# Softmax squares written by ScalarE, and one sum for two y events

## The diff under test

For softmaxes 1 to 4 VectorE no longer clears the overlapping part of the square, writes the scaled band and folds the part beyond its end back. It computes total x 0.01 and its reciprocal; ScalarE then writes the folded part and the band as two copies with that scale (`fill_square`, one slot after the reciprocal, or after the last exponentials). `expd` and `scores` become two halves of one buffer. Softmax 0 stays on VectorE, with the added small operation. And `y_sum` runs once for two y events of 16 samples, over both halves of `ytmp`.

```diff
@@ -125,10 +125,11 @@
         w_lo = sb("w_lo", [128, 128], f32r)
         ident = sb("ident", [128, 128])
         attn_b_sb = sb("attn_b_sb", [128, 1])
-        scores = sb("scores", [128, PAIRS])
-        expd = sb("expd", [128, PAIRS])
+        soft = sb("soft", [128, 2 * PAIRS])
+        expd, scores = soft[:, 0:PAIRS], soft[:, PAIRS:2 * PAIRS]
         neg_max = sb("neg_max", [128, 1])
         total = sb("total", [128, 1])
+        per_cent = sb("per_cent", [128, 1])
         inv_total = sb("inv_total", [128, 1])
         square = sb("square", [128, WIDE * FIELDS])
         yrows = sb("yrows", [STACKED, 2 * YSTACKS, DIM])
@@ -184,8 +185,8 @@
         s_sc_out = sem("s_sc_out")
         s_max = sem("s_max")
         s_exp = sem("s_exp")
+        s_total = sem("s_total")
         s_inv = sem("s_inv")
-        s_clear = sem("s_clear")
         s_band = sem("s_band")
         s_fold0 = sem("s_fold0")
         s_square = sem("s_square")
@@ -450,23 +451,20 @@
                 row, at = YROWS * j, YEVENTS * t + j
                 dve.wait_ge(s_y, at + 1)
 
-                wait(dve, s_z, at - 1)
+                wait(dve, s_z, at - at % 2)
                 nc.vector.tensor_tensor(ytmp[:, at % 2, :].rearrange("p (b h i) -> p b h i", h=2, i=SIDE), lower(t, row),
                                         pp[:, AUX, :].rearrange("p (b h i) -> p b h i", h=2, i=SIDE),
                                         ALU.mult).then_inc(s_ymul, 1)
 
             def y_sum(t, j):
 
-                row, at = YROWS * j, YEVENTS * t + j
+
+                n = j % 2 + 1
+                at, row = YEVENTS * t + j, TILE * t + YROWS * (j - j % 2)
                 dve.wait_ge(s_ymul, at + 1)
-                nc.vector.tensor_reduce(zT[:, TILE * t + row:TILE * t + row + YROWS],
-                                        ytmp[:, at % 2, :].rearrange("p (b i) -> p b i", i=LOWER),
-                                        axis=AX, op=ALU.add).then_inc(s_z, 1)
-
-            half = FIELDS - SHIFTS
-            wrapped = AP(tensor=square, offset=half * FIELDS,
-                         ap=[[WIDE * FIELDS, 128], [FIELDS, SHIFTS], [1, SHIFTS]])
-            beyond = AP(tensor=square, offset=SQUARE + half, ap=[[WIDE * FIELDS, 128], [1, SHIFTS], [FIELDS, SHIFTS]])
+                nc.vector.tensor_reduce(zT[:, row:row + n * YROWS],
+                                        ytmp[:, 0:n, :].rearrange("p h (b i) -> p (h b) i", i=LOWER),
+                                        axis=AX, op=ALU.add).then_inc(s_z, n)
 
             def softmax_max(u):
                 if u < TILES:
@@ -477,26 +475,20 @@
                     dve.wait_ge(s_scores, ALL // 2)
                     nc.vector.tensor_reduce(neg_max[:, :], pp[:, SCX:SCX + 2, 0:PAIRS // 2], axis=mybir.AxisListType.XY,
                                             op=ALU.max, negate=True).then_inc(s_max, 1)
+
+            def scaled(dst, pairs):
+                return nc.vector.tensor_scalar(dst, pairs, inv_total[:, 0:1], None, ALU.mult)
+
+            def softmax_scale(u):
+
+                dve.wait_ge(s_exp, u + 1)
+                wait(dve, s_square, u)
+                nc.vector.tensor_scalar(per_cent[:, :], total[:, :], 0.01, None, ALU.mult).then_inc(s_total, 1)
+                dve.wait_ge(s_total, u + 1)
+                nc.vector.reciprocal(inv_total[:, :], per_cent[:, :]).then_inc(s_inv, 1)
                 if u > 0:
-                    dve.wait_ge(s_square_out, 16 * u)
-                    nc.vector.memset(wrapped, 0.0).then_inc(s_clear, 1)
-
-            def scaled(dst, pairs):
-                return nc.vector.tensor_scalar(dst, pairs, inv_total[:, 0:1], 100.0, ALU.mult, ALU.mult)
-
-            def softmax_scale(u):
-
-                dve.wait_ge(s_exp, u + 1)
-                nc.vector.reciprocal(inv_total[:, :], total[:, :]).then_inc(s_inv, 1)
+                    return
                 dve.wait_ge(s_inv, u + 1)
-                if u > 0:
-                    dve.wait_ge(s_clear, u)
-                    band = AP(tensor=square, offset=FIELDS,
-                              ap=[[WIDE * FIELDS, 128], [FIELDS, SHIFTS], [FIELDS + 1, FIELDS]])
-                    scaled(band, expd[:, :].rearrange("p (s i) -> p s i", i=FIELDS)).then_inc(s_band, 1)
-                    dve.wait_ge(s_band, u + 1)
-                    nc.vector.tensor_tensor(wrapped, wrapped, beyond, ALU.add).then_inc(s_square, 1)
-                    return
 
                 lane = [4 * DIM, 128]
                 for h, e in enumerate(ring0):
@@ -537,7 +529,7 @@
                     softmax_max(t)
                 if t == TILES - 1 and k == CUT + 4:
                     softmax_scale(t)
-                if k - 1 in Y_SLOTS[t]:
+                if k - 1 in Y_SLOTS[t] and y_event(t, k - 1)[1] % 2 == 1:
                     y_sum(*y_event(t, k - 1))
                 if n + 1 < ALL:
                     low_part(n + 1)
@@ -673,7 +665,7 @@
             def scores_out(u):
                 tiles, part = (u + 1, 0) if u < TILES - 1 else (TILES - 1, CUT) if u == TILES - 1 else (TILES, 0)
                 act.wait_ge(s_scores, (QUADS * tiles + part) // 2)
-                wait(act, s_exp, u)
+                wait(act, s_square, u)
                 if u == 0:
                     first = PAIRS - RINGED.pairs
                     nc.scalar.activation(scores[:, 0:first], pp[:, SCX, 0:first], ACT.Copy)
@@ -691,6 +683,23 @@
                 else:
                     nc.scalar.activation(expd[:, :].rearrange("p (c n) -> p c n", c=2), pp[:, SCX:SCX + 2, 0:PAIRS // 2],
                                          ACT.Exp, bias=neg_max[:, 0:1], accum_out=total[:, 0:1]).then_inc(s_exp, 1)
+
+            half = FIELDS - SHIFTS
+            wrapped = AP(tensor=square, offset=half * FIELDS,
+                         ap=[[WIDE * FIELDS, 128], [FIELDS, SHIFTS], [1, SHIFTS]])
+            ring_end = AP(tensor=soft, offset=(SHIFTS - 1) * FIELDS + half,
+                          ap=[[2 * PAIRS, 128], [1 - FIELDS, SHIFTS], [FIELDS, SHIFTS]])
+            band = AP(tensor=square, offset=FIELDS, ap=[[WIDE * FIELDS, 128], [FIELDS, SHIFTS], [FIELDS + 1, FIELDS]])
+
+            def fill_square(u):
+
+
+                act.wait_ge(s_inv, u + 1)
+                act.wait_ge(s_square_out, 16 * u)
+                nc.scalar.activation(wrapped, ring_end, ACT.Copy, scale=inv_total[:, 0:1]).then_inc(s_band, 1)
+                act.wait_ge(s_band, u + 1)
+                nc.scalar.activation(band, expd[:, :].rearrange("p (s i) -> p s i", i=FIELDS), ACT.Copy,
+                                     scale=inv_total[:, 0:1]).then_inc(s_square, 1)
 
             high_part(0)
             relu_x(0)
@@ -703,10 +712,14 @@
                     scores_out(t - 1)
                 if t > 0 and k == 3:
                     exponentials(t - 1)
+                if t > 1 and k == 5:
+                    fill_square(t - 1)
                 if t == TILES - 1 and k == CUT + 1:
                     scores_out(t)
                 if t == TILES - 1 and k == CUT + 3:
                     exponentials(t)
+                if t == TILES - 1 and k == CUT + 5:
+                    fill_square(t)
                 for q in range(2, STRIPS):
                     if n == 2 * strip_begin(q):
                         make_diag(q)
@@ -727,6 +740,7 @@
                 relu_y(n)
             act.wait_ge(s_mlpload, 80)
             exponentials(TILES)
+            fill_square(TILES)
 
             def hidden1(c0, n, m, bank):
                 nc.scalar.activation(h1[:, m * BATCH + c0:m * BATCH + c0 + n], pp[:, bank, 0:n], ACT.Relu,
```

More of the change, by code:

```diff
@@ L479, in softmax_max @@
                                             op=ALU.max, negate=True).then_inc(s_max, 1)
-                if u > 0:
-                    dve.wait_ge(s_square_out, 16 * u)
-                    nc.vector.memset(wrapped, 0.0).then_inc(s_clear, 1)
             def scaled(dst, pairs):
-                return nc.vector.tensor_scalar(dst, pairs, inv_total[:, 0:1], 100.0, ALU.mult, ALU.mult)
+                return nc.vector.tensor_scalar(dst, pairs, inv_total[:, 0:1], None, ALU.mult)
             def softmax_scale(u):
                 dve.wait_ge(s_exp, u + 1)
-                nc.vector.reciprocal(inv_total[:, :], total[:, :]).then_inc(s_inv, 1)
-                dve.wait_ge(s_inv, u + 1)
-                if u > 0:
-                    dve.wait_ge(s_clear, u)
-                    band = AP(tensor=square, offset=FIELDS,
-                              ap=[[WIDE * FIELDS, 128], [FIELDS, SHIFTS], [FIELDS + 1, FIELDS]])
-                    scaled(band, expd[:, :].rearrange("p (s i) -> p s i", i=FIELDS)).then_inc(s_band, 1)
-                    dve.wait_ge(s_band, u + 1)
-                    nc.vector.tensor_tensor(wrapped, wrapped, beyond, ALU.add).then_inc(s_square, 1)
-                    return
+                wait(dve, s_square, u)
+                nc.vector.tensor_scalar(per_cent[:, :], total[:, :], 0.01, None, ALU.mult).then_inc(s_total, 1)
```

(5 more changed lines are left out.)

## The program it belongs to

```python
def attention(gnn_feature, x, attn_W, attn_b):          # x: 512 x 33 x 128
    row, col = np.triu_indices(33, k=1)
    inner = x[:, row] * x[:, col]                       # 528 pairs
    fm = relu(einsum('bpd,ad->bpa', inner, attn_W) + attn_b)
    scores = einsum('ba,bpa->bp', gnn_feature, fm)
    attn = softmax(scores, axis=1)
    attn_output = einsum('bp,bpd->bd', attn, inner) * 100.0
    return concatenate([gnn_feature, attn_output], axis=1)
z = attention(r_gnn_feature, e, attn_W, attn_b)
h = concatenate([z, r_gnn_feature], axis=1)
h = maximum(h @ W_top1 + b_top1, 0.0)
h = maximum(h @ W_top2 + b_top2, 0.0)
y = h @ W_top3
```

## Baseline

| what | before |
|---|---|
| time, median of 3 runs | 628.2 us |
| time of the profiled execution | 628.15 us |
| its span in the profile | 626.3 us |
| TensorE matmul busy | 601.2 us (96%) |
| VectorE busy | 570.2 us (91%) |
| ScalarE busy | 515.8 us (82%) |
| TensorE's waits for a product (L411) | 4.3 us in 4 waits |
| chain that ended last, by engine | PE 71%, issue 13%, DVE 12%, ACT 1% |

### Its profile

How to read it: one execution, slowest core, us unless ns; L and a number is a source line. 1 busy time by engine, 2 the same in 40 slices (tenths; PEclk the granted TensorE clock), 3 DMA queues, 4 the chain that set the end, 5 groups by cost and what they waited for, 6 DMA issues and landing times.

```text
span 626.3 us, 11735 instructions
## 1 busy us (share of the span) xinstructions
PE 601.2 (96%) x4689; PEld 436.5 (70%) x4689; DVE 570.2 (91%) x364; ACT 515.8 (82%) x621; POOL 229.4 (37%) x143
## 2 busy tenths in 40 slices
PE   2599999999999999999999999999999999999998
PEld 1267888877776777777766777777766777765765
DVE  4299999999999999999999999999999999999943
ACT  2389999999898988978899889978898878788641
POOL 6785788856888558888000000000000000000000
PEclk9989999999999999999999999999999999999999
DMA  2113111131113332121302000010002511002200
GB/s 63 50 30 121 58 36 30 36 116 59 35 31 110 104 116 65 38 71 30 140 2 77 22 22 23 22 43 1 2 0 77 157 43 43 22 2 86 63 37 13
DMA packets 44234, 32.81 MB, mean 52 GB/s; under 512 B 22867, under 2 KB 40534, under 8 KB 43670
## 3 DMA queue, kind: packets, MB, share of 16 engines
q1 hardware_dynamic: 39382, 15.03, 9.4%
q0 software_dynamic: 4800, 17.05, 8.2%
HBM read 20.98 MB, written 11.08 MB: 51 GB/s over the span
## 4 chain that ended last, share of the span: by engine, by line
PE 71%; issue 13%; DVE 12%; POOL 2%; ACT 1%; DMA 1%; DVEq 0%; ACTq 0%
PE pp L811 31%; PE pp L796 17%; PE pp L842 14%; DVE low L437 8%; PE pp L852 3%; POOL rows L353 2%; DVE prod L411 2%; PE pp L762 2%; PE pp L885 1%; PE pp L901 1%; DVE zT L462 1%; ACT fm L658 1%; ACT high L650 0%; PE pp L911 0%; PE pp L770 0%
## 5 line engine op out<-in xcount | busy, mean ns | idle before, releaser
L658 ACT ACTIVATE fm<-pp,attn_b_sb 128x512 f32<-128x512 f32 (+6 forms) x384 | 311.0, 852 | 70.8 <-PE pp L811 48.2
L411 DVE TENSOR_TENSOR prod<-emb 128x2112 f32<-128x2112 f32 (+2 forms) x128 | 301.7, 2358 | 29.8 <-ACT emb L596 18.6
L437 DVE TENSOR_TENSOR low<-prod,high 128x1536 fp32r<-128x1536 f32 (+1 forms) x128 | 220.0, 1719 | 5.0 <-ACT high L650 4.0
L369 POOL DMA_INDIRECT rows<-in_tbl_dram,ids_sb x99 | 181.9, 1837 | 51.9 <-issue 29.0
L650 ACT ACTIVATE high<-prod 128x1536 fp32r<-128x1536 f32 (+1 forms) x128 | 188.4, 1472 | 2.7 <-DVE prod L411 2.7
L811 PE MATMUL pp<-high,w_hi 128*128 128x512 f32 (+1 forms) x384 | 170.8, 445 | 0.0
L796 PE MATMUL pp<-prod,wT 128*128 128x288 f32 (+3 forms) x512 | 161.0, 437 | 5.5 <-DVE prod L411 4.3
L811 PE MATMUL pp<-low,w_hi 128*128 128x512 f32 (+1 forms) x384 | 149.7, 390 | 0.3 <-DVE low L437 0.3
L811 PE MATMUL pp<-high,w_lo 128*128 128x512 f32 (+1 forms) x384 | 148.9, 388 | 0.0
L796 PEld LDWEIGHTS pp<-prod,wT 128*128 128x128 f32 x512 | 91.6, 190 | 54.2 <-issue 27.3
L842 PE MATMUL pp<-fm,diag 128*32 128x264 f32 (+2 forms) x2560 | 127.8, 344 | 0.1
(11 more groups left out here) (81 smaller groups left out, 162.2 us busy)
## 6 DMA issues: line engine op xcount, KB each, us to landing
rows_scratch<-rows POOLq DMA_DIRECT2D x4, 2048.0 KB, 7.6
yrows<-rows_scratch SPq DMA_DIRECT2D x29, 256.0 KB
rows<-in_tbl_dram,ids_sb POOLq DMA_INDIRECT x132, 2.9
square_scratch<-square SPq DMA_DIRECT2D x4, 528.0 KB, 2.7
ymat<-square_scratch SPq DMA_DIRECT2D x116, 16.0 KB
rows<-in_W_top_dram SPq DMA_DIRECT2D x1, 768.0 KB, 5.7
emb<-rows_scratch SPq DMA_DIRECT2D x1, 768.0 KB, 8.9
square_scratch<-ytmp SPq DMA_DIRECT2D x1, 512.0 KB, 2.8
```

Of the source, the lines that this page charges most:

```text
L369: pool.indirect_dma_start(out=rows[:, f, :], out_offset=None, in_=tables[f], in_offset=bass.IndirectOffsetOnAxis(ap=ids_sb[:, t, f:f + 1], ...
L411: return nc.vector.tensor_tensor(o, a, b, ALU.mult)
L437: nc.vector.tensor_tensor(low[:, s, 0:YBANKS * sh.ycols].rearrange("p (c g i) -> p c g i", c=YBANKS, g=sh.rows), split_pairs(n), high[:, s ...
L658: return nc.scalar.activation(dst, src, ACT.Relu, bias=attn_b_sb[:, 0:1])
```

## A guess before measuring

TensorE and VectorE were taken as both almost full, with VectorE setting the chain around the softmax slots. 628.2 - 2.2 (softmaxes) - 0.2 (joined sums) + 0.2 (softmax 0) = 626.0 us; predicted 626.1, range 624.8 to 627.6.

## Measured

The kernel needs nearly the same time, 0.5% more.

The kernel after takes 631.09 us (median of 6 runs, 630.16 to 631.75), the kernel before 628.17 us: a ratio of 1.005 with a 95% interval of 1.0039 to 1.006. It is 2.9 us slower, where 626.1 us was forecast.

A forecast was written before the change was run, and what follows sets the result against it.

The forecast's parts named there:

- VectorE's relief: In three softmaxes inside the loop, 1.34 us net off VectorE each returns 0.9, 0.4 and 0.9 us, together 2.2 us.
- The copies: On ScalarE, two added copies take about 1.1 us, in a slot where it idles 0.3 to 0.5 us.
- relu_y and the first MLP relu: ScalarE's relus after the copies: relu_y some 0.6 us later, the MLP relu waiting in the last softmax, both in time.
- The way to be slower that was named: Strided copies at twice the estimate: late relu_y stalls TensorE about 1 us per softmax beyond savings, 630 us; slower: 0.05.
- The joined sum: VectorE's two y sums made one: saves under 0.1 us a pair, mostly under a full TensorE; 0.2 us in all.
- The extra operation of softmax 0: On VectorE in softmax 0, one added small operation may cost 0.2 us.
- The last softmax: There ScalarE's two copies take about as long as VectorE's scale and fold did: no change.

## Looking back

### Why the prediction was wrong

The main cause of the slowdown from 628.2 to 631.1 us: the square of softmax 3, the one that covers the first 80 samples of the last tile inside the loop, is finished 3.4 us later than before, and the first y event that uses it, in slot 27 of that tile, waits for it. The square goes from ScalarE to DRAM and comes back as the matrices that TensorE multiplies the embedding rows with. In the profiled execution, the slowest of six, TensorE stood 2.71 us for them and then ran part of the next slots at half clock, and this place lost 4.35 us in all. Over all executions, two runs show what the lateness is worth. With the first two of those events fed from another tile's matrices, loaded earlier, and everything else as in the change, the kernel took 627.1 us, 4.0 us less than the change; with only the two copies of softmax 3 put back on VectorE one slot earlier it took 627.4 us, 3.65 us less. In the kernel before, with nothing changed but that store held back as long, the time rose by 0.9 us to 629.05 us. So the late store is needed for the loss, and its size hangs also on when TensorE arrives, how long the loads take and whether the clock falls.

- **VectorE's relief: right as a mechanism, half in size.** The forecast was that each of three softmaxes inside the loop returns up to 0.9 us of TensorE's waits for late products, 2.2 us together. The product waits (0.69, 0.35 and 0.71 us) went away as said, but waits for ScalarE's relu of the split part, relu_y, took their place (0.33, 0.76 and 0.73 us). In the trace softmax 1 returned 0.44 us, softmax 3 1.04 us, and softmax 2, where the new wait is longer than the old one, lost 0.37 us, together 1.1 us.
- **The copies: a term sized wrong.** ScalarE's two copies were put at about 1.1 us, by the kernel's 0.60 us copy of 528 elements out of PSUM in one run. They took 0.79 and 1.32 us, 1.9 us from the start of the first to the start of the relu, because they write single elements 34 apart or read them 33 apart: written in one run, the same copies took 0.49 and 0.74 us. relu_y of that slot in softmax 1 started at 338.71 us instead of 337.11, 1.6 us later (1.36 us when TensorE's own shift is taken off) and not 0.6, and TensorE waited up to 0.8 us at a time for the relu, where it was forecast to be in time. With copies written in one run in softmax 1 TensorE gained 1.00 us there, about the 0.9 us of the forecast. VectorE wrote the same band in 0.75 us. Its two copies with these strides, in the run with softmax 3 back on VectorE, took 0.47 and 0.74 us, by the two sizes about 1.0 ns an element; its sums in one run, 0.68 us for 512 and 1.21 us for 1024 elements, also give about 1.0 (both are estimates). So no cost of the stride shows on VectorE, though no run has its copy without the stride. The Trainium skill, page "SBUF — State Buffer", section "Door 1: The DMA port swizzle", says of strides that each access that crosses to a new 16-byte line pays a penalty. ScalarE's copies agree (1.32 against 0.74 us for 528 elements); VectorE's show no sign of it.
- **The step that failed: the sum followed ScalarE's result only as far as relu_y.** The square itself has a reader, and the time for which that reader waits was put at nothing without a reason; it is the 4.35 us of the profiled execution. The forecast asked whether relu_y and the first MLP relu would be in time, and never dated the store of softmax 3, whose y events begin three slots after the scale; those of softmaxes 1 and 2 begin five and four slots after it, and there no wait appeared. Softmax 3 had some 2.5 us in hand before the change, an estimate: its first four loads were issued by 575.26, TensorE took the matrices of the kernel after 2.17 us after the end of their last issue, and before the change it took them at 579.98. The change used up more: copies that start one slot later and take 0.7 us longer moved the store from 569.43 to 572.82, TensorE came 0.97 us earlier, and the loads' issue took 1.07 us longer.
- **The way to be slower that was named was the wrong one, and its 630 us is near the measured time by chance.** If the copies cost twice the estimate, late relus were to cost about 1 us per softmax beyond the saving. The copies came near that (1.9 us for 1.1 us) and the late relus cost TensorE 1.8 us in three waits, but that is about what the product waits had cost before, and with all of them in place the kernel ran at 627.1 us once the matrices were there.
- **The joined sum: wrong in sign by itself.** One sum for two y events was put at a saving of 0.2 us. Added alone to the kernel before it cost 1.25 us (629.4 us): it moves 0.6 us of work from a slot in which VectorE has room into the slots before the softmax, which VectorE sets. With the squares on ScalarE those slots have room, and softmaxes 1 and 2 come out alike with joined and separate sums. The change with separate sums took 628.8 us, though, 2.25 us less than the change: its store was as late, but its wait at slot 27 was 1.69 us and the clock stayed up. That the sums set how long the issue or the landing of the loads takes was not shown, so this part of the loss has an open cause.
- **The small terms.** The extra operation of softmax 0 cost 0.18 us, as forecast (0.2). The last softmax was forecast to take as long as before; measured from its last scores, its store left 0.9 us later (607.73 - 602.09 us before, 611.98 - 605.46 after), and 0.2 us of that reached the end.

### What to carry to other kernels

When work moves to an engine with more idle time, follow its output to the reader and not only the engine's own next operation: a result that goes through DRAM has a date, and the softmax with the shortest way from scale to first use is the one to check first. Price a moved copy by a row with the same pattern of addresses on the same engine; a row of the same size is not enough. And two small operations joined into one are not free when the first stood in a slot with room and the joined one stands where its engine sets the pace.

### What the runs showed of the hardware

- ScalarE's copy of 528 elements took 0.74 us in one run and 1.34 us with a stride of 34 elements; VectorE's took 0.75 us with that stride. A constant in place of the scale per partition saved 0.07 to 0.11 us a copy. The Trainium skill, page "ScalarE: Activation LUTs", section "What ACT_TABLE_LOAD costs", has about 93 ns for each such operand. The runs agree.
- After a stall of 2.71 us in a stream that was otherwise nearly full the granted clock fell to 0.50, the 1.2 GHz level, and a matmul of 128x472 took 0.60 instead of 0.38 us. It fell too after a stall of 2.98 us at the same place, in the kernel with some copies written in one run. After stalls of 1.47 us (the kernel before with the store held back) and 1.69 us (the change with separate sums) it stayed at 1.00. So in the kernel after a wait for a DMA cost some 1.5 us beyond its own length.
- SyncE's issue of one matrix load takes 0.43 us, but a single one took 1.52 us (and row loads 1.15 and 1.17 us in two other runs), at different places in different kernels; the kernel before has a matrix load of 1.17 us where nothing waits for it. From the start of its issue the last of the four loads that the first y event waits for landed after 2.05 to 3.80 us. The cause of either stays open.
